# One more value product ahead of the loop, value rounding in two iterations, and another order of splits in a two-layer transformer on eight cores

## The chip, the cores and the metric

The kernel is one launch on the 8 NeuronCores of one Trainium2 chip. The metric is the device time of the slowest core, in microseconds (us). Each core computes 256 of the 2048 rows of the result; the keys and values of all 2048 context rows are computed by every core for itself, so that no core waits for another.

## The reference, cut to what matters

There are two layers over x (4 x 512 rows, width 512), with a context of the same shape. All arithmetic is float32 unless it is said otherwise.

```
x = x + L0_xattn(layernorm(x), ctx)    # 128-blocks of both sides rounded to fp8, then one product
x = x + L0_ffn(layernorm(x), ...)      # top-2 of 8 experts, each a low-rank adapter on a shared
                                       # 512 -> 2048 -> 512 block with a GELU
x = x + L1_xattn(layernorm(x), ctx)    # attention, 16 heads of 32:
    q = fq_sym(q / sqrt(32), per row and head);  k = fq_sym(k, per row and head)
    v = fq_sym(v, per head and column, over all 2048 rows)
    attn = fq_unsigned(softmax(q k^T));  out = attn @ v;  return out @ Wp + bp
x = x + L1_ffn(layernorm(x), ...)      # ternary weights, scaled by 1 / mean(|w|)
# fq_sym: s = max|x| / 127; round(x / s) * s
```

The two facts that the change touches: a value column can be rounded only when its largest entry over all 2048 rows is known, and the ternary weights need the mean of |w| over the whole of w1 and of w2.

## The kernel before, in words

`build_front` computes everything up to the query steps, `build_attention` the second attention, and a last part the second feed-forward. The change is in `build_front` alone. Each engine's program there is written out by hand, in order, and engines meet in semaphores. There is no planner: an engine stands at an instruction until its semaphore is high enough, and everything behind it on that engine stands too.

**The work of the front.** A *value product* (`v_product(i)`, L805) is 4 float32 matmuls that give 128 value columns (group g) of 512 context rows (quarter n), transposed; piece i is group i // 4, quarter i % 4. ScalarE adds the bias and writes it to `VT` (`v_added`, L457). Four pieces make a group, and VectorE rounds a whole group in `v_steps(g)`: largest absolute entry (L584), scale and its reciprocal (L585, L586), multiplication and rounding (L587), and the bf16 steps `VTB` (L590). TensorE then transposes the steps in two halves (`v_transpose`, L818), and ScalarE copies each half out (`v_copied`, L462). A *key product* (`k_product(t)`, L774 to L776 into f_kp) is 12 matmuls of operands split in a high and a low part; VectorE rounds the keys (`k_steps`, L595 to L613), TensorE transposes them (`k_transpose`, L832), ScalarE copies them (`k_copied`, L466).

**The loop.** Sixteen rounds f = 0 to 15, one for each 128 of the 2048 hidden columns. TensorE's order in a round is: `adapter(f, 0)` (L851), `w1(f + 1)` (12 split matmuls for the next round's hidden columns), a value transpose if this is a turn round, a value product if there is one, `k_product(f + 1)`, the other value transpose, a wait for the first GELU, `adapter(f, 1)`, `down(f - 1)`, and `k_transpose(f)`. In this text a round ends at its L832. ScalarE: first GELU (L518), `k_copied(f - 1)`, `v_copied`, `v_added`, the high part of the context tile f + 2, second GELU (L530), `high_w1(f + 2)` (L423, the high part of the weight block), two sums of absolute weights (`abs_sum`, L449, in rounds 0 to 6), the high part of the mix, `high_w2(f + 1)`. GpSimd subtracts each high part to give the low one (L287). VectorE: `k_steps(f)`, the mix of both experts (L722, L723), its low part (L287), and in some rounds `v_steps`.

**What is shared.** Products of values and keys take turns in the two banks of `KP` in the order of the list `KP_USES`; the product that uses a bank waits until the one two places ahead was read (`kp_free`). All transposes and the sums of the weight totals (L930, round 7) take turns in the one bank `KTR` in the order of `TURNS`: each waits until the previous user's result was copied out; for the weight totals, until the semaphore `iw_s` is 1. SyncE loads weight block f + 4 (640 KB) when `down(f)` is done.

Pieces 0 to 6 are computed ahead of the loop, 7 to 11 in rounds 0 to 4, and 12 to 15 after it.

Of the kernel before, what the change touches and what calls it, by code (L numbers as in the profile page):

```python
# [23 lines left out]
ALU = mybir.AluOpType  # L24
ACT = mybir.ActivationFunctionType
AX = mybir.AxisListType.X
# [92 lines left out]
def build_front(nc, c, a, s):  # L119
# [5 lines left out]
    EARLY = 7  # L125
# [3 lines left out]
    V_STEPS_AT = {0: 1, 4: 2}  # L129
    V_TURN_AT = {1: 0, 3: 1, 6: 2}  # L130
    LOOPED = (KB - 1) * NB
    with ExitStack() as ctx:
# [156 lines left out]
        with nc.Block() as block:  # L289
# [131 lines left out]
            def _(act):  # L421
# [37 lines left out]
                def v_copied(i):  # L459
                    g, h = i // 2, i % 2  # L460
                    act.wait_ge(vtr_s, i + 1)
                    act.copy(c["v"][:, 8 * h:8 * h + 8, g * P:(g + 1) * P], blocks(KTR[:, :].bitcast(BF16), P)).then_inc(vi_s, 1)  # L462
# [38 lines left out]
                v_added(5)  # L501
                act.wait_ge(*of_pe("logitsT"))
# [6 lines left out]
                v_added(6)  # L509
# [4 lines left out]
                for f in range(FB):  # L514
# [12 lines left out]
                    if f in V_TURN_AT:  # L527
                        v_copied(2 * V_TURN_AT[f] + 1)
                    act.wait_ge(h_s, f * 2 + 2)
# [3 lines left out]
                    if f + 2 < FB:  # L533
                        high_w1(f + 2)
# [22 lines left out]
            def _(dve):  # L557
# [22 lines left out]
                def v_steps(g):  # L580

# [4 lines left out]
                    st.then(dve.reciprocal(rv[:, g:g + 1], sv))  # L586
# [87 lines left out]
                v_steps(0)  # L674

# [37 lines left out]
                dve.tensor_tensor(TA[:, 1, :], TA[:, 1, :], TA[:, 0, :], ALU.subtract).then_inc(t_s, 1)  # L713
                dve.wait_ge(bk_in, 16)
                for f in range(FB):
                    gelu = GE[:, f % 2, :, :]
                    k_steps(f)
                    dve.wait_ge(g_s, f * 2 + 2)
# [14 lines left out]
                    if f in V_STEPS_AT:  # L733
                        v_steps(V_STEPS_AT[f])
                    if f == MEANS_AT:
                        dve.wait_ge(*of_pe("ffn_w_totals"))
                        st.then(dve.tensor_reduce(wt[:, :], blocks(KTR[:, 0:2 * CHUNKS], CHUNKS), AX, ALU.add))
# [3 lines left out]
                        dve.wait_ge(iw_s, 1)  # L741
# [28 lines left out]
            def _(pe):  # L770
# [120 lines left out]
                v_product(3)  # L891
                v_product(4)
                for j in range(QT):
                    pe.wait_ge(z_s, QT + j + 1)
                    z_transpose(ACC[:, j, :], j, zp_s)
                v_product(5)
# [14 lines left out]
                v_product(6)  # L911
# [5 lines left out]
                last.then_inc(of_pe_s, 1)  # L917
                pe.wait_ge(mk_s, 3 * QT)
# [4 lines left out]
                for f in range(FB):  # L923
                    adapter(f, 0)
                    if f + 1 < FB:
                        w1(f + 1)
# [830 lines left out]
```

## Time and profile before

| | us |
|---|---|
| median of 3 runs | 384.98 (384.34 to 386.02) |
| the profiled execution | 385.58 |
| its span on the slowest core (core 5) | 383.9 |
| spans of the eight cores | 372.6 to 383.9 |
| TensorE busy in the span | 324.9 (85%) |
| VectorE busy | 271.8 (71%) |
| ScalarE busy | 209.2 (55%) |
| GpSimd busy | 156.8 (41%) |

The profile is of one execution on core 5. PE is TensorE's matmuls, PEld its weight loads, DVE VectorE, ACT ScalarE, POOL GpSimd, SPq SyncE's DMA queue. The span is what lies between the first and the last instruction; the execution's own time is 1.7 us longer. The loop of the front runs from 66 to 217 us, the second attention begins at 237 us.

### The profile page before, as it was taken

Reading aid. Unit: us, or ns where it says so; the run is one execution under the profiler, and the core shown is the slowest. Engines: PE = TensorE matmul, PEld = TensorE weight load, DVE = VectorE, ACT = ScalarE, POOL = GpSimd, SP = SyncE. Lnnn points to the kernel's source line nnn. Section 1 sums busy time; section 2 is a strip of 40 time slices with the busy share of each in tenths; the row PEclk is TensorE's granted clock in tenths of the full one; section 3 lists DMA queues with packets and bytes.
Section 4 is the critical chain, followed back from the end, with each engine's and each line's share of the span. In section 5 each row is a group of like instructions: output and inputs, shape, how many; then the busy total and the mean of one; then the engine's idle time right before and its main releaser. Section 6 shows DMA issues by size and latency. Waiting matters only on the chain. (4 is left out here: it accounts for less than half of the span.)

```text
span 383.9 us, 6194 instructions; the slowest of 8 cores (372.6 to 383.9 us)
## 1 busy us (share of the span) xinstructions
PE 324.9 (85%) x2232; PEld 212.0 (55%) x2232; DVE 271.8 (71%) x534; ACT 209.2 (55%) x325; POOL 156.8 (41%) x229
## 2 busy tenths in 40 slices
PE   0497598879999989799999998887888888869796
PEld 0243265546766776677877643345566666653342
DVE  1697996387333754656775756999999999854873
ACT  1143434355654746334533512795999999950661
POOL 1100453233433524445552110466686776853310
PEclk9999898999999989899999999998999999968999
DMA  6999803033335452225230082579688799100001
GB/s 133 285 327 248 239 4 109 1 111 113 131 113 178 178 179 68 70 69 178 81 127 0 15 328 85 242 250 294 228 255 329 231 285 349 39 3 0 0 0 57
DMA packets 17327, 56.94 MB, mean 148 GB/s; under 512 B 2448, under 2 KB 3216, under 8 KB 14224
## 3 DMA queue, kind: packets, MB, share of 16 engines
q1 hardware_dynamic: 17008, 56.01, 44.6%
q10 hardware_dynamic: 288, 0.52, 0.5%
q8 instruction: 18, 0.29, 0.3%
q14 instruction: 13, 0.11, 0.1%
HBM read 55.88 MB, written 0.66 MB: 147 GB/s over the span
## 5 line engine op out<-in xcount | busy, mean ns | idle before, releaser
L1194 DVE CUSTOM_DVE_ANT_0 d_scores<-d_ps,key_scales_bcast 128x1024 f32<-128x1024 f32 x64 | 75.8, 1216 | 2.4 <-issue 0.8
L1142 ACT ACTIVATE d_steps<-d_scores,d_bias,query_scales 128x2048 uint16<-128x2048 f32 x32 | 67.3, 2102 | 5.8 <-POOL d_bias L1118 5.6
L287 POOL TENSOR_TENSOR f_ffn_low<-f_ffn,f_w_high 128x512 fp32r<-128x512 f32 x32 | 44.2, 1381 | 60.6 <-ACT f_w_high L423 60.6
L805 PE MATMUL f_kp<-ctxT,key_scales_bcast 128*128 128x512 f32 x112 | 54.7, 633 | 0.0
L1279 PE MATMUL d_ps<-key_stepsT,query_stepsT 128*128 128x512 bf16 x128 | 38.6, 386 | 12.0 <-DVE d_max L1194 10.7
L1307 PE MATMUL shared_banks<-identb,d_steps 128*128 128x128 bf16 x512 | 36.6, 225 | 5.9 <-DVE d_stepsT L1218 3.8
L722 DVE TENSOR_TENSOR f_mix<-f_gelu,f_ratio_bcast 128x256 f32<-128x256 f32 x16 | 6.8, 424 | 42.5 <-ACT f_gelu L530 42.5
L287 POOL TENSOR_TENSOR f_ctx_split<-ctxT,f_ctx_split 128x512 fp32r<-128x512 f32 x16 | 20.6, 1291 | 37.9 <-ACT f_ctx_split L423 37.7
L1307 PEld LDWEIGHTS shared_banks<-identb,d_steps 128*128 128x128 bf16 x512 | 30.4, 100 | 7.8 <-DVE d_stepsT L1218 5.0
L805 PEld LDWEIGHTS f_kp<-ctxT,key_scales_bcast 128*128 128x128 f32 x112 | 22.0, 205 | 22.7 <-issue 22.5
L1319 PEld LDWEIGHTS d_po<-value_steps,d_stepsT 128*128 128x128 f16 x512 | 20.8, 97 | 14.6 <-DVE d_stepsT L1218 3.7
L774 PE MATMUL f_kp<-f_wk_low_high,f_ctx_split 128*128 128x512 f32 x64 | 28.1, 439 | 0.8 <-DVE f_qk L595 0.8
L530 ACT ACTIVATE f_gelu<-f_ph,f_bias 128x256 f32<-128x256 f32 x16 | 7.6, 475 | 35.7 <-PE f_ph L851 35.7
L776 PE MATMUL f_kp<-f_wk_low_high,f_ctx_split 128*128 128x512 f32 x64 | 26.0, 407 | 0.0
L775 PE MATMUL f_kp<-f_wk_low_high,f_ctx_split 128*128 128x512 f32 x64 | 26.0, 406 | 0.0
L457 ACT ACTIVATE key_scales_bcast<-f_kp,bvT 128x512 f32<-128x512 f32 x12 | 8.2, 687 | 29.7 <-PE f_kp L805 27.2
L373 POOL TENSOR_TENSOR f_rstd<-f_ve,power 128x1 f32<-128x1 f32 x6 | 3.6, 592 | 50.9 <-DVE f_ve L566 50.9
L1135 ACT COPY d_stepsT<-shared_banks 128x512 uint32<-128x512 uint32 x37 | 20.8, 583 | 4.3 <-PE shared_banks L1307 4.3
L774 PE MATMUL f_ph<-f_zT_split,f_w_high 128*128 128x256 f32 x64 | 21.2, 332 | 2.1 <-POOL f_ffn_low L287 1.9
L1319 PE MATMUL d_po<-value_steps,d_stepsT 128*128 128x32 bf16 x512 | 22.1, 178 | 0.1
L1117 POOL TENSOR_SCALAR d_minus_largest<-d_max,d_minus_sq 128x1 f32<-128x1 f32 x32 | 11.9, 371 | 24.8 <-DVE d_max L1194 22.3
L423 ACT CAST f_w_high<-f_ffn 128x512 fp32r<-128x512 f32 x32 | 19.7, 616 | 3.8 <-PE shared_banks L776 3.8
(270 smaller groups left out, 745.2 us busy)
## 6 DMA issues: line engine op xcount, KB each, us to landing
key_scales_bcast<-s_skT SPq DMA_DIRECT2D x16, 1024.0 KB, 6.7
f_ffn<-in_ffn SPq DMA_DIRECT2D x16, 640.0 KB, 4.1
key_scales_bcast<-in_w1T SPq DMA_DIRECT2D x8, 512.0 KB, 5.7
key_scales_bcast<-in_w2T SPq DMA_DIRECT2D x8, 512.0 KB, 5.7
d_w<-in_w1T SPq DMA_DIRECT2D x4, 1024.0 KB, 7.6
d_w<-in_w2T SPq DMA_DIRECT2D x4, 1024.0 KB, 11.7
ctxT<-in_ctxT SPq DMA_DIRECT2D x3, 1024.0 KB, 13.6
ctxT<-in_ctxT SPq DMA_DIRECT2D x4, 256.0 KB, 9.2
```

The source lines that it names most:

```text
L287: return eng.tensor_tensor(out.bitcast(F32R), x, y, ALU.subtract)
L423: return act.copy(to.bitcast(F32R), of)
L774: pe.matmul(out, r(left[0]), r(right[0]), start=start, stop=False)
L775: pe.matmul(out, r(left[1]), r(right[0]), start=False, stop=False)
L776: return pe.matmul(out, r(left[0]), r(right[1]), start=False, stop=stop)
L805: step = pe.matmul(kp(("v", i)), WV[:, g, q, :], CTX[:, NB * n:NB * (n + 1), q, :], start=(q == 0), stop=(q == KB - 1))
L1135: act.copy(PT[:, u, :].bitcast(U32), PP[:, u % SLOTS, :].bitcast(U32)).then_inc(eva_s, 1)
L1142: act.activation(PI[:, j, :], S[:, j, :], ACT.Exp, bias=nb[:, w, j:j + 1], scale=c["sq"][:, w % QT, HG * (w // QT) + j:HG * (w // QT) + j ...
L1194: dve.tensor_tensor_reduce(S[:, j, h * HALF:(h + 1) * HALF], PS[:, u % 2, :], SK[:, head % RING, h * HALF:(h + 1) * HALF], 1.0, -3.0e38, A ...
L1279: last = pe.matmul(PS[:, h, q * 512:(q + 1) * 512], Q[:, w % QT, w // QT, j, :], K[:, w // QT, at:at + 512], start=True, stop=True)
L1307: last = pe.transpose(PP[:, u % SLOTS, t * 64:(t + 1) * 64].bitcast(BF16), PI[:, j, at:at + P].bitcast(BF16), c["identb"][:, :])
L1319: last = pe.matmul(PO[:, w % 2, j, :], PT[:, u, t * P:(t + 1) * P].bitcast(F16), V[:, 8 * h + t, HD * at:HD * (at + 1)], start=(h == 0 and ...
```

## The change: what it does

- **EARLY = 8.** Piece 7 is computed ahead of the loop, and the loop's pieces 8 to 11 fall in rounds 0 to 3, so that group 2 is complete a round sooner. Ahead of the loop TensorE runs pieces 3 to 5 in one go, puts parts of piece 6 between and behind the transposes of z, half of piece 7 ahead of the router's logits and half behind the adapter's product, and takes `w1(1)` out of round 0 and puts it between the transposes of the masks and the product of the ratios.
- **v_steps in two.** `v_largest(g)` is the reduction and the scale, `v_steps(g)` the two long multiplications. Group 0 moves from before the router's scores to behind them, right ahead of the loop. Group 1 was rounded in round 0; now its largest entry is found in round 0 and it is rounded in round 1. Group 2 was rounded in round 4; now round 3 and round 4. The transposes of group 2 move from round 6 to round 5.
- **The bank of the weight sums.** In round 7 VectorE's sum over L930's result now comes right behind `k_steps(7)` and raises `iw_s` itself; before, it came behind the round's mix, and `iw_s` rose three instructions later.
- **The order of splits on ScalarE.** `high_w1(f + 2)` comes ahead of the round's second GELU, not behind it.

```diff
-    EARLY = 7
+    EARLY = 8
...
-    V_STEPS_AT = {0: 1, 4: 2}
-    V_TURN_AT = {1: 0, 3: 1, 6: 2}
+    V_LARGEST_AT = {0: 1, 3: 2}
+    V_STEPS_AT = {1: 1, 4: 2}
+    V_TURN_AT = {1: 0, 3: 1, 5: 2}
...
                 high_ctx(0)
                 v_added(5)
+                v_added(6)
                 act.wait_ge(*of_pe("logitsT"))
...
                 high_w2(0)
-                v_added(6)
+                v_added(7)
...
                     if f in V_TURN_AT:
                         v_copied(2 * V_TURN_AT[f] + 1)
+                    if f + 2 < FB:
+                        high_w1(f + 2)
                     act.wait_ge(h_s, f * 2 + 2)
                     act.activation(GE[:, f % 2, 1, :], PH[:, f % 2, 0:TQ], ACT.Gelu_apprx_tanh, bias=BIAS1[:, f:f + 1]).then_inc(g_s, 1)
                     if f == FB - 1:
                         act.preload_act_table(ACT.Exp)
-                    if f + 2 < FB:
-                        high_w1(f + 2)
...
-                def v_steps(g):
-
+                def v_largest(g):
                     vt, sv = VT[:, g % 2, :], c["sv"][:, g:g + 1]
                     dve.wait_ge(vt_s, NB * (g + 1))
                     st.then(dve.tensor_reduce(av[:, g:g + 1], vt, AX, ALU.max, apply_absolute_value=True))
                     st.then(dve.tensor_scalar(sv, av[:, g:g + 1], 1.0 / QMAX, 1e-8, ALU.mult, ALU.max))
-                    st.then(dve.reciprocal(rv[:, g:g + 1], sv))
+                    st.did(dve.reciprocal(rv[:, g:g + 1], sv))
+
+                def v_steps(g):
+                    vt = VT[:, g % 2, :]
+                    st.settle()
                     st.then(dve.tensor_scalar(vt, vt, rv[:, g:g + 1], ROUND, ALU.mult, ALU.add))
...
-                v_steps(0)
-
...
+                v_largest(0)
+                v_steps(0)
                 dve.wait_ge(bk_in, 16)
                 for f in range(FB):
                     gelu = GE[:, f % 2, :, :]
                     k_steps(f)
+                    if f == MEANS_AT:
+                        dve.wait_ge(*of_pe("ffn_w_totals"))
+                        dve.tensor_reduce(wt[:, :], blocks(KTR[:, 0:2 * CHUNKS], CHUNKS), AX, ALU.add).then_inc(iw_s, 1)
...
                     if f in V_STEPS_AT:
                         v_steps(V_STEPS_AT[f])
+                    if f in V_LARGEST_AT:
+                        v_largest(V_LARGEST_AT[f])
                     if f == MEANS_AT:
-                        dve.wait_ge(*of_pe("ffn_w_totals"))
-                        st.then(dve.tensor_reduce(wt[:, :], blocks(KTR[:, 0:2 * CHUNKS], CHUNKS), AX, ALU.add))
+                        dve.wait_ge(iw_s, 1)
...
-                v_product(3)
-                v_product(4)
-                for j in range(QT):
-                    pe.wait_ge(z_s, QT + j + 1)
-                    z_transpose(ACC[:, j, :], j, zp_s)
-                v_product(5)
+                for i in range(3, 6):
+                    v_product(i)
+                pe.wait_ge(z_s, QT + 1)
+                z_transpose(ACC[:, 0, :], 0, zp_s)
+                v_part(6, 0)
+                pe.wait_ge(z_s, QT + 2)
+                z_transpose(ACC[:, 1, :], 1, zp_s)
+                for q in range(1, KB):
+                    v_part(6, q)
+                for q in range(2):
+                    v_part(7, q)
...
-                v_product(6)
+                for q in range(2, KB):
+                    v_part(7, q)
                 pe.wait_ge(mk_s, 2 * QT)
...
                 last.then_inc(of_pe_s, 1)
+                w1(1)
                 pe.wait_ge(mk_s, 3 * QT)
...
                 k_product(0)
                 for f in range(FB):
                     adapter(f, 0)
-                    if f + 1 < FB:
+                    if 1 < f + 1 < FB:
                         w1(f + 1)
```

## Rows read from the trace of the kernel before

**Rows 1.** Cores: span and mean granted TensorE clock.
```profile
core 1: 372.9 us, clock 0.982
...
core 5: 383.9 us, clock 0.964
```

**Rows 2.** Timeline of PE ahead of the loop: start, us, operation, [idle before, releaser].
```profile
43.66 0.66 PE L867 MATMUL shared_banks<-ident,wp_scaled 128*128 128x128 f32 x4 [2.95 <-DVE wp_scaled L571]
...
53.93 0.29 PE L905 MATMUL shared_banks<-ident,f_logitsT 8*128 8x8 f32 x2
...
60.52 0.40 PE L916 MATMUL shared_banks<-identb,f_mask 128*128 128x128 bf16 x4 [1.24 <-DVE f_mask L696]
...
61.85 0.48 PE L774 MATMUL f_kp<-f_wk_low_high,f_ctx_split 128*128 128x512 f32 x1
...
...
66.52 0.47 PE L774 MATMUL f_ph<-f_zT_split,f_w_high 128*128 128x256 f32 x1
...
68.12 3.60 PE L805 MATMUL f_kp<-ctxT,key_scales_bcast 128*128 128x512 f32 x8
```

**Rows 3.** Timeline of PE in the loop: ends of rounds (L832) and waits.
```profile
74.78 0.39 PE L832 MATMUL f_ktr<-identb,f_qk_steps 128*128 128x128 bf16 x4
...
77.55 0.38 PE L774 MATMUL f_ph<-f_zT_split,f_w_high 128*128 128x256 f32 x1 [1.90 <-POOL f_ffn_low L287]
...
79.86 0.61 PE L818 MATMUL f_ktr<-identb,f_vT_steps 128*128 128x128 bf16 x8 [0.64 <-ACT key_stepsT L466]
...
84.72 0.47 PE L774 MATMUL f_kp<-f_wk_low_high,f_ctx_split 128*128 128x512 f32 x1 [0.76 <-DVE f_qk L595]
...
114.93 0.40 PE L832 MATMUL f_ktr<-identb,f_qk_steps 128*128 128x128 bf16 x4
...
126.32 0.40 PE L832 MATMUL f_ktr<-identb,f_qk_steps 128*128 128x128 bf16 x4
...
136.19 0.40 PE L832 MATMUL f_ktr<-identb,f_qk_steps 128*128 128x128 bf16 x4 [2.11 <-DVE f_qk_steps L613]
...
146.42 0.40 PE L832 MATMUL f_ktr<-identb,f_qk_steps 128*128 128x128 bf16 x4
...
157.88 0.59 PE L832 MATMUL f_ktr<-identb,f_qk_steps 128*128 128x128 bf16 x4 [2.28 <-DVE weight_inverse L740]
...
167.06 0.40 PE L832 MATMUL f_ktr<-identb,f_qk_steps 128*128 128x128 bf16 x4
...
174.67 0.40 PE L832 MATMUL f_ktr<-identb,f_qk_steps 128*128 128x128 bf16 x4
```

**Rows 4.** Windows of core 5: length, busy (x) by engine, PEclk, DMA share, GB/s.
```profile
62.00:66.00 4.00, 4.00 (x12) 3.15 (x12) 1.28 (x4) 1.37 (x2) 0.00 (x0) 0.57 0.69 243
...
236.00:384.00 148.00, 120.98 (x1337) 75.60 (x1335) 124.04 (x236) 107.11 (x126) 79.37 (x158) 0.95 0.51 172
```

**Rows 5.** Timeline of DVE.
```profile
53.60 2.34 DVE L590 TENSOR_SCALAR f_vT_steps<-key_scales_bcast 128x2048 bf16<-128x2048 f32 x1
...
62.89 0.42 DVE L713 TENSOR_TENSOR f_t<-f_t 128x256 f32<-128x256 f32 x1
...
128.01 2.28 DVE L584 TENSOR_REDUCE f_av<-key_scales_bcast 128x1 f32<-128x2048 f32 x1
...
132.03 1.23 DVE L590 TENSOR_SCALAR f_vT_steps<-key_scales_bcast 128x2048 bf16<-128x2048 f32 x1
133.17 0.69 DVE L595 TENSOR_TENSOR f_qk<-f_kp,attention_out 128x512 f32<-128x512 f32 x1
```

**Rows 6.** Timeline of ACT and POOL.
```profile
74.98 0.47 ACT L530 ACTIVATE f_gelu<-f_ph,f_bias 128x256 f32<-128x256 f32 x1 [2.03 <-PE f_ph L851]
75.35 0.62 ACT L423 CAST f_w_high<-f_ffn 128x512 fp32r<-128x512 f32 x1
...
53.59 1.27 POOL L287 TENSOR_TENSOR f_ffn_low<-f_ffn,f_w_high 128x512 fp32r<-128x512 f32 x1 [1.54 <-ACT f_w_high L423]
```

**Rows 7.** DMA issues of the page: tensors, queue, count, KB each, us to landing.
```profile
f_ffn<-in_ffn SPq DMA_DIRECT2D x16, 640.0 KB, 4.1
```

More of the change, by code:

```diff
@@ L740, in _ @@
                         dve.reciprocal(iw[:, :], c["mw"][:, 0:2]).then_inc(iw_s, 1)
-                        dve.wait_ge(iw_s, 1)
+                        dve.wait_ge(iw_s, 2)
                         dve.wait_ge(sg_s, 1)
```

## The prediction, made before the run

> **What bounds the kernel now.** I read the cores first: core 5 has the longest span, core 1 is 11 us shorter and has the higher granted clock [rows 1]. Then TensorE's timeline through the front, because everything after the loop starts when the loop ends. The reader should see two things. A plain round takes 7.61 us (167.06 to 174.67) with no wait in it [rows 3], so from round 8 on the loop is TensorE's own work and nothing on another engine counts. Before that, TensorE waits: 2.95 and 1.24 us ahead of the loop [rows 2]; 1.90, 0.64 and 0.76 us in round 1, 2.11 in round 5, 2.28 in round 7 [rows 3]. And after some waits the granted clock falls to half for about 3.3 us although TensorE is busy: from 62 to 66 us the mean is 0.57 [rows 4]; a round that begins so takes 9.18 us (157.88 to 167.06) in place of 7.61 [rows 3], that is 1.6 us more. I count by the ends of rounds (L832), since the time that the last of them moves is the time that the kernel moves.
>
> **Ahead of the loop.** A value product is 3.60 us busy [rows 2]; for its share of the time I take 3.5: from 68.12 to 74.78 [rows 2, 3] stand one, a key product and two adapters, 6.66 us, and key product and adapter are 3.0 (below). TensorE gets 1.5 products more before the logits, 5.3 us. It is paid by the 2.95 us wait [rows 2], which piece 5 now fills, by a second one of 1.26 us for the other half of z, which piece 6 fills, and by the slow stretch that came behind them (1.7 us): 5.9 us. So the logits come no later, and these products cost nothing; without that cover they would cost their 5.3. VectorE no longer stands in v_steps(0) when the transposed logits are ready at 53.93 + 0.29 = 54.2 [rows 2]; it did until 53.60 + 2.34 = 55.9 [rows 5]. Scores, masks and ratios come 1.6 us earlier: the masks' transposes at 58.9 for 60.52 [rows 2]. w1(1) costs 1.6 us (66.52 to 68.12) [rows 2] wherever it stands; now it fills the time in which VectorE makes the ratios, and with the ratios' product (0.9, 60.95 to 61.85) key product 0 starts at 61.4 for 61.85 [rows 2]. With its adapter it took 66.52 - 61.85 = 4.67 us at a mean clock of 0.57 over 4 us [rows 2, 4], so 0.43 x 4 = 1.7 us were lost; with one wait of 1.4 us ahead of it in place of two I take the full clock, 3.0 us. Product 8 starts at 64.5 for 68.12.
>
> v_largest(0) and v_steps(0) now stand between the scores and k_steps(0). They take 133.17 - 128.01 = 5.16 us [rows 5]; the scores' last instruction ends at 62.89 + 0.42 - 1.6 = 61.7 [rows 5], or 62.2 as it needs the ratios' product, so k_steps(0) starts at 67.4 and frees at 68.1 the bank that key product 1 needs, where TensorE would be ready at 64.5 + 3.5 = 68.0: a tie, and I put 0.6 us for it, a semaphore on either side. Round 0 ends at 64.5 + 6.66 + 0.6 = 71.8 for 74.78: **-3.0 us**.
>
> **Round 1.** high_w1(2) was made at 75.35 behind the second GELU, and TensorE waited 1.90 us for GpSimd's low part [rows 3, 6]. Ahead of the GELU it falls in ScalarE's 2.03 us of idle time [rows 6]: that wait goes. What is late next is the bank: the value transpose at 79.86 waits for k_copied(0), which comes 4.88 us behind the start of the second GELU at 74.98, with two sums, two high parts and a GELU between [rows 3, 6]. One high part less (0.53 to the next start) leaves 4.35. So one wait of about 2.4 us stands where 1.90 and 0.64 stood: I gain only 0.5. The 0.76 us wait for k_steps(1) goes with half of its cause, as v_largest alone is now in round 0: -1.0 with what hangs on it. After round 1: **-4.6**.
>
> **Rounds 2 and 3.** Rounds that follow a value product began w1 0.4 us late behind GpSimd's low part, twice here and once in round 7, and the 0.64 wait repeats in round 3 (0.53). All come from ScalarE's order: -0.9 together, **-5.5**.
>
> **Round 4** loses its value product: 126.32 - 114.93 = 11.39 becomes 7.61 [rows 3], -3.8. But v_largest(2), 2.70 us of the 5.16, now stands ahead of k_steps(4). By the same order of work as in the rows, VectorE ends that at 117.1, when TensorE is ready for the transpose at 117.0: a tie, **-9.2**, and the mix of round 4 comes a microsecond late.
>
> **Rounds 5 and 6** hold the step that I trust least. Before, the full v_steps(2) made k_steps(5) late, hence 2.11 us, and the slow clock after it; the transposes came in round 6. Now they come in round 5, first thing after w1(6), 2.1 us behind the end of round 4, at 119.3. v_steps(2) begins when the mix's low part is out, at 118.8, and takes 5.16 - 2.70 = 2.46 us: 121.3. GpSimd's subtraction for w2 starts in the same moment; L590 took 2.34 us beside such a subtraction (53.60 and 53.59) and 1.23 alone [rows 5, 6]: 1.1 us more, so 122.4. I take that value, as the cases are alike; the other end is nothing. TensorE waits 3.1 us (2.0 without it). Round 5 ends 6.5 us later at 128.9, or 130.5 with the slow clock. The Trainium skill (SBUF — State Buffer, Who interferes with whom) has the ports of VectorE and GpSimd as an exclusive lock, first come first served, which tensor_scalar can take and a reduction never; by it the collision is new here, as the reduction was what stood beside that subtraction before, and the trace's two durations of L590 agree. By it the sum is the one above; were the ports free, 1.1 us less. Round 6 is then plain: 7.6 for 10.23 (136.19 to 146.42) [rows 3]. After it: -9.9, with the slow clock **-8.3**.
>
> **Round 7.** VectorE stood idle between k_steps(7) and the mix, waiting for the GELU; a sum of 16 numbers fits there, and it frees the bank well ahead of the transpose, which L740 (the reciprocal behind the mix) did not. The 2.28 us wait goes, with the 1.6 us of slow clock in round 8 [rows 3]. 157.88 - 146.42 = 11.46 becomes 8.1: -3.3. Round 8: 9.18 becomes 7.6, -1.6. Together with the before: -14.8 without slow stretches, -13.2 with one.
>
> **Slow stretches that replace old ones.** Waits of 2.11 and 2.28 us were followed by one on core 5 [rows 3]; 1.90 us was not. Nor is it every core's lot: the part of its span that a core spends at half clock is twice what its mean lacks to 1, 27.6 us on core 5 and 13.4 on core 1 [rows 1]. The new waits of 2.4 us (round 1) and 3.1 us (round 5) are as long or longer. For the slowest of eight cores I take both: 2 x 1.6 off the gain. Sum: -14.8 + 3.2 = **-11.6 us**.
>
> high_w1 ahead of the GELU can hold the GELU back if the block is late: blocks land 4.1 us after their issue [rows 7], which is at the end of the round before, and the GELU starts 5.6 us after it; 0.6 us of cast fits, with 0.9 to spare. Nothing that the change adds touches the stages behind the loop.
>
> 385.6 - 11.6 = 374.0 for the profiled execution, which was 0.6 above the median: **373.4 us**.
>
> **Rivals.**
> (a) Fewer slow stretches: the 3.1 us wait is 2.0, or the clock holds as it mostly does on core 1. -13.2 to -15: 370 to 372.
> (b) The early stage gives less: the slow clock stays on key product 0 (1.6) and the wait for the bank in round 0 grows. Speaks for it: 1.4 us of idle still ends just before. -8 to -10: 375 to 377.
> (c) No gain in round 5 and on: v_steps(2) or k_steps(4) come so late that the transpose costs what the product gave. VectorE would have to be 4 us behind what its rows give. -5 or so: 380.
> (d) Slower than before: the clock in the stages behind the loop. Over 236 to 384 us its mean is 0.95 [rows 4], and TensorE is busy for 121 of 148 us; a hundredth less costs at most 1.3 us, and the phase in which this stage meets the clock will be a new one. From a mean of about 0.86 down the 11.6 us are eaten up; at 0.84 the time is 373.4 + 11 x 1.3 = 388. Against it: the whole spans of core 1 and core 5 differ by two hundredths only [rows 1].
> (e) The change does not do what it says: the wait in round 7 stays, as VectorE's new sum waits for L930 and the mix behind it. Against it: L930 stands in TensorE's order ahead of key product 8, some 3 us ahead of the GELU on which the mix waits, and the sums of weights that it needs end in round 6. It would keep the 3.9 us: 377.
>
> **How the numbers follow.** Two slow stretches, as forecast: 45%. (a) 27%. (b) 18%. (c) with (e) 5%. (d) 3% slower, and 2% ending within 0.5%. 0.5% (1.9 us) is about what a measurement of this kernel can tell from no change. The range from 369 (no slow stretch, and the early stage a little better) to 378 (all of (b)) leaves out (c), (d) and tails of the others, some 15 to 20%. Faster 0.93, same 0.04, slower 0.03.
>
> **What would show it.** The end of round 0 (L832) at 72, of round 8 at about 152 to 155 on the slowest core for 167.06; no wait above 0.3 us on L832 in rounds 5 and 7; one wait of 2 to 2.5 us on L818 in round 1 released by ScalarE, and one of 2 to 3 us on L818 in round 5 released by VectorE's L590; the 1.90 us behind GpSimd gone. Round 5's wait absent, or one above 4 us, would show that I misplaced VectorE's work; an unchanged end of round 0 that the stage ahead of the loop is not TensorE's. The forecast is wrong if the slowest core's loop ends less than 8 or more than 16 us earlier.

## The result, and the profile after

The changed kernel takes 376.4 us (median of 10 runs, 375.5 to 382.6) against 385.1 us (382.9 to 386.3): a ratio of 0.980, with a 95% interval of 0.976 to 0.984, so 2.0% and 8.6 us faster. That it is faster is clear of the noise; whether the gain is a full 2% the interval leaves open. 373.4 us was forecast. In many of the later executions the cores of a die ran at a granted clock near 0.91 whatever the kernel; what is compared here between kernels is therefore the mean span of the cores whose granted clock was above 0.955. By that measure the kernel before has 379.5 us (84 spans, standard error 0.36) and the changed one 372.1 us (96 spans, 0.36), 7.4 us less; in the job of the last four runs 378.6 and 371.8. The standard errors take the spans as independent of each other. In the experiments below they are 0.5 to 0.8 us, so that a difference of 1 us between two kernels is within the noise.

The cores of the changed kernel's profiled execution (which took 380.6 us, one of its longer ones):

```profile
core 1: 370.1 us, clock 0.989
...
core 2: 367.8 us, clock 0.981
...
core 5: 378.7 us, clock 0.972
```

The spread of the cores hardly changed (367.8 to 378.7 for 372.6 to 383.9), but the slow cores are partly others (before 0, 2, 5 and 7, after 4, 5 and 7), so one core's difference says little. The reader should therefore work with the means over the eight cores. Worked out from the ends of rounds (L832 before, L841 after) of all eight cores:

| mean over eight cores, us (the forecast's terms are from core 5) | before | after | difference | forecast |
|---|---|---|---|---|
| end of round 0 | 71.7 | 68.7 | -3.0 | -3.0 |
| round 1 | 16.0 | 16.2 | +0.2 | -1.6, +1.6 for a slow stretch |
| rounds 2 and 3 | 24.1 | 24.8 | +0.6 | -0.9 |
| round 4 | 11.4 | 8.2 | -3.2 | -3.7 |
| rounds 5 and 6 | 19.8 | 20.6 | +0.8 | +0.9, a slow stretch in it |
| rounds 7 and 8 | 19.8 | 17.0 | -2.8 | -4.9 |
| from the end of round 14 to the end | 171.4 | 171.3 | -0.1 | 0 |
| sum | | | -7.4 | -11.6 |

TensorE's timeline on core 5 after the change (start, us, operation, idle before and what ended it), the answer to [rows 2, 3]:

```profile
56.78 0.40 PE L931 MATMUL shared_banks<-identb,f_mask 128*128 128x128 bf16 x4 [1.41 <-DVE f_mask L699]
...
58.85 0.48 PE L783 MATMUL f_kp<-f_wk_low_high,f_ctx_split 128*128 128x512 f32 x1
...
61.74 0.59 PE L860 MATMUL f_ph<-f_t,f_ffn 128*128 128x256 f32 x2
62.17 3.60 PE L814 MATMUL f_kp<-ctxT,key_scales_bcast 128*128 128x512 f32 x8
65.92 0.48 PE L783 MATMUL f_kp<-f_wk_low_high,f_ctx_split 128*128 128x512 f32 x1 [0.16 <-DVE f_qk L600]
...
69.23 0.39 PE L841 MATMUL f_ktr<-identb,f_qk_steps 128*128 128x128 bf16 x4
...
73.78 0.64 PE L827 MATMUL f_ktr<-identb,f_vT_steps 128*128 128x128 bf16 x8 [1.89 <-ACT key_stepsT L467]
74.23 5.35 PE L814 MATMUL f_kp<-ctxT,key_scales_bcast 128*128 128x512 f32 x8
...
92.38 0.47 PE L783 MATMUL f_kp<-f_wk_low_high,f_ctx_split 128*128 128x512 f32 x1 [1.24 <-DVE f_qk L600]
...
117.97 0.40 PE L841 MATMUL f_ktr<-identb,f_qk_steps 128*128 128x128 bf16 x4
...
125.39 1.02 PE L827 MATMUL f_ktr<-identb,f_vT_steps 128*128 128x128 bf16 x8 [5.12 <-DVE f_vT_steps L595]
...
146.20 0.37 PE L946 MATMUL f_ktr<-weight_sums,ones 128*128 128x16 f32 x2 [1.97 <-ACT key_stepsT L467]
```

Gone are the 2.95 us of [rows 2] and the 1.90, 0.76, 2.11 and 2.28 us of [rows 3]. Key product 0 takes from 58.85 to the adapter at 61.74, 2.9 us in place of 4.4. New are 1.89 us in round 1, 1.24 in round 2 and 5.12 in round 5; in round 7 the sums of the weight totals wait 1.97 us for the bank where they waited 0.61. The value product behind the wait of round 1 is 5.35 us busy and not 3.60; the windows show why (length, busy (x) by engine, PEclk, DMA share, GB/s), to be read beside [rows 4]:

```profile
62.00:66.00 4.00, 3.84 (x11) 1.58 (x10) 3.83 (x7) 0.67 (x2) 0.00 (x0) 1.00 0.02 6
...
73.00:77.00 4.00, 3.21 (x12) 1.70 (x13) 3.83 (x7) 1.65 (x3) 1.14 (x1) 0.65 0.54 201
74.00:78.00 4.00, 4.00 (x13) 1.87 (x10) 3.76 (x9) 1.01 (x1) 0.14 (x1) 0.57 0.35 129
...
236.00:379.00 143.00, 114.82 (x1318) 73.14 (x1317) 118.63 (x227) 105.02 (x124) 78.43 (x156) 0.95 0.54 168
```

From 62 to 66 us the clock is now full; the slow stretch stands at 74 to 78, with the same mean of 0.57, and round 1 took 16.2 us on all eight cores. ScalarE's timeline through rounds 4 and 6 shows something that core 5 did not have before (three other cores had such waits, of at most 0.7 us), waits that a DMA ends:

```profile
114.57 0.62 ACT L424 CAST f_w_high<-f_ffn 128x512 fp32r<-128x512 f32 x1 [0.76 <-DMA f_ffn<-in_ffn]
115.74 0.47 ACT L534 ACTIVATE f_gelu<-f_ph,f_bias 128x256 f32<-128x256 f32 x1 [0.55 <-PE f_ph L860]
118.73 1.06 ACT L450 ACTIVATE key_scales_bcast<-key_scales_bcast 128x1024 f32<-128x1024 f32 x1 [2.52 <-DMA key_scales_bcast<-in_w2T]
...
121.09 0.39 ACT L424 CAST f_mix_split<-f_mix 128x256 fp32r<-128x256 f32 x1
...
140.53 0.62 ACT L424 CAST f_w_high<-f_ffn 128x512 fp32r<-128x512 f32 x1 [3.44 <-DMA f_ffn<-in_ffn]
```

And VectorE and GpSimd in round 5, the answer to [rows 5, 6]:

```profile
121.51 0.42 DVE L288 TENSOR_TENSOR f_mix_split<-f_mix,f_mix_split 128x256 fp32r<-128x256 f32 x1 [2.81 <-ACT f_mix_split L424]
121.85 1.28 DVE L592 TENSOR_SCALAR key_scales_bcast<-key_scales_bcast,f_rv 128x2048 f32<-128x2048 f32 x1
123.17 2.17 DVE L595 TENSOR_SCALAR f_vT_steps<-key_scales_bcast 128x2048 bf16<-128x2048 f32 x1
...
122.07 2.17 POOL L288 TENSOR_TENSOR f_ffn_low<-f_ffn,f_w_high 128x512 fp32r<-128x512 f32 x1 [5.54 <-ACT f_w_high L424]
```

L592 began at 121.85 and kept its 1.28 us. GpSimd's subtraction began in its course and was stretched to 2.17 us; L595 behind it took 2.17 and not 1.23. The two took turns, as the Trainium skill has it (SBUF — State Buffer, Who interferes with whom: the shared ports are an exclusive lock, and the order of issue decides who waits). The price was 0.9 us; 1.1 was forecast.

The same collision costs time at two places where none was forecast. In round 2 `v_steps(1)` on core 5 meets a subtraction that began 0.35 us ahead of it, 2.29 us for 1.28:

```profile
88.09 2.29 DVE L592 TENSOR_SCALAR key_scales_bcast<-key_scales_bcast,f_rv 128x2048 f32<-128x2048 f32 x1
...
87.74 1.55 POOL L288 TENSOR_TENSOR f_ffn_low<-f_ffn,f_w_high 128x512 fp32r<-128x512 f32 x1 [1.97 <-ACT f_w_high L424]
```

In round 4 four cores (1, 3, 4, 7) wait 0.8 to 1.1 us for `k_steps(4)`. On these ScalarE had waited 1.7 to 2.6 us for the weight block; its high part and GpSimd's subtraction then came late and stretched one instruction of `k_steps(4)` by 0.9 to 1.1 us. On the other four the block was 0.5 to 0.8 us late, at most 0.1 us was stretched, and TensorE did not wait. VectorE and GpSimd on core 1:

```profile
117.06 1.29 DVE L603 TENSOR_SCALAR f_key_scales<-f_am 128x16 f32<-128x16 f32 x1
...
117.01 1.29 POOL L288 TENSOR_TENSOR f_ffn_low<-f_ffn,f_w_high 128x512 fp32r<-128x512 f32 x1 [1.09 <-ACT f_w_high L424]
```

And VectorE on core 0:

```profile
114.19 0.18 DVE L603 TENSOR_SCALAR f_key_scales<-f_am 128x16 f32<-128x16 f32 x1
```

### The profile page after: what moved, and what is told of

It reads as the page before. It is cut to its first block and busy times, and to the rows that moved or that the text cites. A ratio compares the mean times of both kernels' runs of the same rounds, so it can differ in the third digit from the quotient of the medians.

```text
span 378.7 us, 6194 instructions; the slowest of 8 cores (367.8 to 378.7 us)
## 1 busy us (share of the span) xinstructions
PE 321.4 (85%) x2232; PEld 208.8 (55%) x2232; DVE 277.3 (73%) x534; ACT 210.1 (55%) x325; POOL 155.9 (41%) x229
## 5 line engine op out<-in xcount | busy, mean ns | idle before, releaser
L288 POOL TENSOR_TENSOR f_ffn_low<-f_ffn,f_w_high 128x512 fp32r<-128x512 f32 x32 | 42.7, 1336 | 63.6 <-ACT f_w_high L424 63.5
L1295 PE MATMUL d_ps<-key_stepsT,query_stepsT 128*128 128x512 bf16 x128 | 39.0, 390 | 12.0 <-DVE d_max L1210 10.6
L730 DVE TENSOR_TENSOR f_mix<-f_gelu,f_ratio_bcast 128x256 f32<-128x256 f32 x16 | 11.4, 713 | 31.2 <-ACT f_gelu L534 31.2
L424 ACT CAST f_w_high<-f_ffn 128x512 fp32r<-128x512 f32 x32 | 19.8, 619 | 19.2 <-DMA f_ffn<-in_ffn 16.4
L783 PE MATMUL f_kp<-f_wk_low_high,f_ctx_split 128*128 128x512 f32 x64 | 27.0, 422 | 1.4 <-DVE f_qk L600 1.4
L785 PE MATMUL f_kp<-f_wk_low_high,f_ctx_split 128*128 128x512 f32 x64 | 25.7, 402 | 0.0
L784 PE MATMUL f_kp<-f_wk_low_high,f_ctx_split 128*128 128x512 f32 x64 | 25.7, 402 | 0.0
L783 PE MATMUL f_ph<-f_zT_split,f_w_high 128*128 128x256 f32 x64 | 20.4, 319 | 0.7 <-POOL f_ffn_low L288 0.6
L1116 POOL TENSOR_SCALAR ctxT<-d_w_rounded 128x512 bf16<-128x512 int16 x32 | 19.6, 612 | 2.7
```

The lines of the kernel that those rows point to most:

```text
L288: return eng.tensor_tensor(out.bitcast(F32R), x, y, ALU.subtract)
L424: return act.copy(to.bitcast(F32R), of)
L783: pe.matmul(out, r(left[0]), r(right[0]), start=start, stop=False)
L784: pe.matmul(out, r(left[1]), r(right[0]), start=False, stop=False)
L785: return pe.matmul(out, r(left[0]), r(right[1]), start=False, stop=stop)
L1295: last = pe.matmul(PS[:, h, q * 512:(q + 1) * 512], Q[:, w % QT, w // QT, j, :], K[:, w // QT, at:at + 512], start=True, stop=True)
```

## The experiments

All are read from the ends of rounds and from the mean span, both of the cores above the same clock, with the standard error of the span in brackets. Before: 379.5. Changed kernel: 372.1.

### Where round 5 loses: the turn of group 2 back in round 6

```diff
-    V_TURN_AT = {1: 0, 3: 1, 5: 2}
+    V_TURN_AT = {1: 0, 3: 1, 6: 2}
```

> The changed kernel with the transposes of value group 2 back in round 6. Theory (TensorE waits in round 5 for VectorE's steps, 2.8 to 5.1 us on the eight cores, plus a slow stretch): the wait on the value transposes goes, k_steps(5) still stands behind v_steps(2) and leaves a wait of 0.5 to 2.6 us on the key transposes of round 5; round 5 falls from 11.6 to 15.5 us to 8 to 10, round 6 rises by 1 to 1.2: 2 to 4 us faster than the changed kernel, 372.5 to 374.5. Rival (the stall only moves to the key transposes, at the same size): no difference, 376.

377.0 us (median of 4) for 376.4, mean span 370.9 (0.6), 1.2 under the changed kernel and not clear of noise. The wait on the value transposes went, and one on the key transposes came, 1.1 to 3.8 us, as v_steps(2) still stands ahead of k_steps(5). Rounds 5 and 6 took 9.74 and 9.85 us (means over the cores) for 13.01 and 7.61: 1.0 us less together, where 2 to 4 were expected. The turn's place is worth little; the stall moves. The rival was nearer than the theory, in the time (376 expected) too.

### Late transfers: the weight halves made small

The loads of w1 and w2 for the sums shrink from 512 to 64 KB each, all but the first two; the sums, and the scales made from them, are then those of other numbers.

```diff
+                    if n >= RA:
+                        sp.dma_start(WA[:, n % RA, 0:P], a["w1T"][0:P, 0:P]).then_inc(wabs_in[n % RA], 16)
```

> The changed kernel with its loads of w1 and w2 for the sums of absolute values cut from 512 KB to 64 KB each, apart from the first two (the sums are then taken over what lies in the buffer; all instructions but the transfers stay). Theory (in rounds of 7.6 us the transfers come late, ScalarE waits for them in order, and the mix's high part, v_steps(2) and the weight totals follow): ScalarE's waits for DMA in rounds 4 and 6 are under 0.3 us, the wait on L827 in round 5 is 2.8 us on all cores in place of 2.8 to 5.1, round 7 takes 8.3 us everywhere in place of 8.3 to 11.3; 3 us faster than the changed kernel, 373 to 374. Rival (the spread between cores comes from the clock): spread and time stay, 376.

Mean span 371.1 (0.5), 1.0 under the changed kernel, which noise can make; four of its five executions have a median of 376.9 us, where 373 to 374 was expected, and the fifth took 402. The theory's 3 us did not come. In single rounds it did better: round 7 took 8.1 us on seven cores and 8.2 on one, for 8.3 to 11.3, and the wait in round 5 was 2.79 us on seven cores and 3.25 on one, for 2.79 to 5.12. TensorE on core 3:

```profile
121.23 1.04 PE L829 MATMUL f_ktr<-identb,f_vT_steps 128*128 128x128 bf16 x8 [2.79 <-DVE f_vT_steps L597]
```

Three things are not as expected. ScalarE still waited 0.6 to 1.4 us for the weight block in round 4 and up to 1.5 in round 6, where under 0.3 was expected; it is the transfers of the sums, not of the blocks, whose lateness reached the wait in round 5. Round 5 still differed between cores, 11.6 us on four of them and 13.0 to 14.6 on the others, all but one with the same wait: that is the slow stretch, there or not, so the spread has both causes, and on the mean round 5 hardly fell (12.8 us for 13.0). And of the 2.5 us by which the loop ended earlier in the profiled execution (round 14 ends at 198.7 on the mean for 201.2) 1.3 are round 7, while 0.6 are round 1, where three cores had no slow stretch this time. The mean span shows 1.0; the stages behind the loop took 173.6 us in that execution for 171.3. Over the runs they take 170.6 to 173.6 with nothing changed in them, so I call that noise and not a loss that I could show.

### The bank: its part undone, and alone

Undone in the changed kernel (and put alone in the kernel before, with the lines turned round):

```diff
                     k_steps(f)
-                    if f == MEANS_AT:
-                        dve.wait_ge(*of_pe("ffn_w_totals"))
-                        dve.tensor_reduce(wt[:, :], blocks(KTR[:, 0:2 * CHUNKS], CHUNKS), AX, ALU.add).then_inc(iw_s, 1)
...
                     if f == MEANS_AT:
-                        dve.wait_ge(iw_s, 1)
+                        dve.wait_ge(*of_pe("ffn_w_totals"))
+                        st.then(dve.tensor_reduce(wt[:, :], blocks(KTR[:, 0:2 * CHUNKS], CHUNKS), AX, ALU.add))
```

> The changed kernel with the sum of the weight totals back behind the mix of round 7 (the bank is freed by the reciprocal). Theory: the 2.3 us wait on the key transposes of round 7 is back, with a slow stretch of 1.6 us on about half of the cores: 2.5 to 4 us slower than the changed kernel, 379 to 380. Rival (round 7 is now bound by late transfers, and the wait hides behind them): within 1 us, 376 to 377.

> The kernel before with one part of the change: the bank of the weight totals is given up by VectorE's sum right behind k_steps(7). Theory (the parts add up by the rounds they touch): round 7 falls from 11.46 us to 9.2, round 8 from a mean of 8.4 to 7.6, nothing else moves; the mean span of the cores falls by 3 us, from 379.4 to 376.4, and the time to 382. Rival (what the loop gains is given back behind it, as the stages there depend on when they start): the end of the loop moves by 3 us, the mean span by under 1.5.

Undone: 381.8 us (median of 8), mean span 374.7 (0.5), 2.5 above the changed kernel, as expected in size. Its wait is back, but smaller. TensorE on core 4:

```profile
144.56 0.38 PE L839 MATMUL f_ktr<-identb,f_qk_steps 128*128 128x128 bf16 x4 [0.79 <-DVE weight_inverse L747]
```

It is 0.77 to 0.79 us on all eight cores, not the 2.28 of [rows 3]: the split ahead of the GELU had already taken 1.5 us off the chain from the GELU to the reciprocal (with the split alone in the kernel before, the wait is 0.78 too). So the wait does not account for the 2.5 us. In the profiled execution round 7 was 1.5 us longer than in the changed kernel, as the weight totals waited up to 2.8 us for the bank, and round 5, which the edit does not touch, 1.1 us; the rest stays open. Alone: mean span 376.1 (0.7), 3.4 under before; rounds 7 and 8 took 9.02 and 7.6 us for 11.46 and a mean of 8.4, as expected: 3.2 us, and what the loop gained came through to the end.

### The split: its part undone, and alone

```diff
-                    if f + 2 < FB:
-                        high_w1(f + 2)
                     act.wait_ge(h_s, f * 2 + 2)
                     act.activation(GE[:, f % 2, 1, :], PH[:, f % 2, 0:TQ], ACT.Gelu_apprx_tanh, bias=BIAS1[:, f:f + 1]).then_inc(g_s, 1)
...
+                    if f + 2 < FB:
+                        high_w1(f + 2)
```

> The changed kernel with the weight block's high part behind the second GELU again. Theory: the 1.90 us wait of TensorE for GpSimd in round 1 is back, but 0.5 us only is lost there, as k_copied(0) came late anyway; 0.4 us of w1 behind GpSimd twice or three times and 0.5 us in round 3 add to it; ScalarE's waits for blocks in rounds 4 and 6 no longer hold back the GELU: 1 to 2 us slower, 377.5 to 378.5. Rival (late blocks ahead of the GELU cost what the order saves elsewhere): no difference or faster, 375 to 376.5.

> The kernel before with one part of the change: the high part of weight block f + 2 ahead of the second GELU. Theory: TensorE's 1.90 us wait for GpSimd in round 1 goes and the wait for the copied keys grows from 0.64 to about 1.9, so that round 1 gains 0.5 us at most and loses up to 1.6 by a slow stretch; rounds 3 and those behind a value product gain 0.3 to 0.5 each, 1.4 together: the mean span 1 to 2 us lower, 377.4 to 378.4. Rival (the order alone is worth what I gave it with the wait gone, 2.4 us and more): 377 or less.

Undone: 378.3 to 379.4 us in three executions (a fourth took 391.6), mean span 373.0 (0.7), 0.8 above the changed kernel, within the noise; the 1.90 us wait for GpSimd in round 1 is back on every core, and round 1 takes 15.0 us on five cores, where no slow stretch follows, for 16.2. That does not show that the order of splits put the slow stretch there: with the changed order and the bank undone, too, five of eight cores had none (14.5 us). Alone: mean span 376.0 (0.7), 3.5 under before, where 1 to 2 were expected and the rival said 2.4 and more. The rounds tell where: round 1 +0.2 (one wait of 2.06 us and a slow stretch, as forecast), rounds 2, 3 and 4 -0.3, -0.5 and -0.3, but round 7 9.97 us for 11.46 and round 8 7.60 for a mean of 8.4. I had not seen that the split also takes part in the wait for the bank.

### The order of the value work alone

The changed kernel without the bank's and the split's part, both as above.

> The changed kernel without the bank's and the split's part, that is the kernel before with the eighth product ahead of the loop, the split rounding and the turn of group 2 in round 5. Theory: 3 us earlier at the end of round 0, 3 us by round 4's product, 1 us lost in round 2 by the wait for k_steps(2), rounds 5 and 6 about even: mean span 4 to 5 us under before, 374.4 to 375.4, so that with 3 for the bank and 1 for the split the parts add up to the 7.6 of the whole. Rival (the parts share a gain): under 373.5.

Mean span 376.1 (0.6), 3.5 under before; 4 to 5 were expected. Rounds 5 and 7 are the costly ones, 11.6 to 14.4 and 11.5 to 14.2 us. Alone the parts give 3.4 (bank), 3.5 (split) and 3.5 (order), 10.4 together; the whole gives 7.4, 3.0 less with a standard error of 1.4. The rounds say where 2.3 of it can be: alone the bank and the split each take the slow stretch of round 8 (0.8 us on the mean), and the split takes 1.5 us of the same wait in round 7 that the bank takes whole; each can be had only once. Transfers that meet the shorter rounds can take the rest, which is not shown.

### VectorE's order mended: the multiplications ahead of the mix

```diff
-    V_STEPS_AT = {1: 1, 4: 2}
-    V_TURN_AT = {1: 0, 3: 1, 5: 2}
+    V_STEPS_AT = {2: 1, 5: 2}
+    V_TURN_AT = {1: 0, 3: 1, 6: 2}
...
                     k_steps(f)
+                    if f in V_STEPS_AT:
+                        v_steps(V_STEPS_AT[f])
```

(and the two lines behind the mix go).

> The changed kernel with the two long multiplications of v_steps moved behind k_steps and ahead of the mix, where VectorE waits for the GELU: group 1 in round 2, group 2 in round 5, its transposes in round 6. Theory (what is lost in rounds 2 and 5 is VectorE's order alone): the 1.25 us wait on key product 3 goes, round 2 takes 11.3 us; rounds 5 and 6 take 7.6 to 8 and 8.8 to 9.2 in place of 13.0 and 7.6 (means): 5 us faster than the changed kernel, mean span 367, time 371. Rival (round 5 is held by ScalarE's waits for transfers in round 4, whatever VectorE does): round 5 stays over 10 us on half of the cores, 374.

Mean span 367.7 (0.5), 4.5 under the changed kernel and 11.8 under before; 367 was expected. Its two fastest executions took 372.7 and 375.0 us (the median of all six was 387.7, against 391.5 for the kernel before in the same job). Round 2 took 11.04 us for 12.52 and round 5 7.61 on every core for 13.0. Round 6 missed: 10.4 to 13.0 us, 11.05 on the mean, where 8.8 to 9.2 were expected, so rounds 5 and 6 together gained 2.0 us and not the 3.4 to 4.2 of the theory. The sum came out by luck: in the profiled execution 0.85 us of its gain are round 1, where four cores had no slow stretch. TensorE on core 0:

```profile
129.57 0.61 PE L827 MATMUL f_ktr<-identb,f_vT_steps 128*128 128x128 bf16 x8 [1.68 <-ACT key_stepsT L467]
```

The mix now comes later, so ScalarE's high part, and behind it on ScalarE the copied keys that hold the bank. It beats both kernels by the mean span, and it settles round 2 and the wait of round 5: what they lost was VectorE's order. In round 2 this includes the collision with GpSimd, which the new place avoids (L592 takes 1.28 us there). The rival, ScalarE's waits for transfers, falls.

### Four more about ScalarE's sums

The changed kernel again, for the same chip; then the mended kernel with the high part of the mix ahead of the sums; the mended kernel with the sums a round later, behind the copied keys; and that move alone in the changed kernel.

```diff
+                    act.wait_ge(mx_s, f + 1)
+                    high(MIXS[:, f % 2, 0, :], MIX[:, :]).then_inc(mh_s, 1)
                     for n in range(EARLY_ABS + f * LOOP_ABS, EARLY_ABS + (f + 1) * LOOP_ABS):
```

(and the same two lines behind the sums go); then

```diff
-    MEANS_AT = 7
+    MEANS_AT = 8
...
                     if f in V_TURN_AT:
                         v_copied(2 * V_TURN_AT[f])
+                    for n in range(EARLY_ABS + (f - 1) * LOOP_ABS, EARLY_ABS + f * LOOP_ABS):
+                        if f >= 1 and n < 2 * CHUNKS:
+                            abs_sum(n)
```

(and the sums behind the second GELU go).

> The changed kernel once more, to stand beside the next three on one chip. Theory (what differs from core to core in rounds 4, 5 and 7 is when transfers land, and what is the same on all is the order of work): round 1 takes 16.2 us or, without a slow stretch, 14.5; round 2 12.52 and round 3 12.24 on every core; round 5 between 11.6 and 15.5; mean span of the cores 371 to 373.

> The kernel with the multiplications of v_steps ahead of the mix (group 1 in round 2, group 2 in round 5, transposes in round 6), and ScalarE's high part of the mix ahead of its two sums of absolute weights. Theory (sums that wait for transfers hold back the mix): rounds 4 to 7 are the same on all cores, but the copied keys still come behind the sums, so the waits on the value transposes in rounds 1 and 6 stay at 1.9 and 1.7 us: mean span 366 to 367.5, against 367.7 without it. Rival (the high part now waits for VectorE's mix where the sums filled the time): 0.5 to 1 us later keys in each round to 6, mean span 369 to 371.

> The same kernel, v_steps ahead of the mix, but with the two sums of absolute weights of each round moved behind the copied keys of the next round, where ScalarE waits for the value product, and the weight totals a round later (round 8). Theory (the copied keys, and through them the bank of the transposes, come late because of the sums): the 1.89 us wait in round 1 and the slow stretch behind it go, round 1 takes 12.5 to 13 us in place of 15.3 (mean), round 6 8.8 in place of 11.05, rounds 7 and 8 together 15.7 in place of 16.6: mean span 5 us lower, 362 to 363, time 366 to 367. Rival (the sums then hold back the second GELU and the weight block's low part): rounds 4 to 7 are 1 us longer each and the mean span is 366 or more.

> The changed kernel with the sums of absolute weights moved as in the one before and the weight totals in round 8, and nothing else. Theory (two causes of their own: ScalarE's sums make the waits of rounds 1 and 7 and 2.1 us or more of the wait in round 5; VectorE's order makes 1.25 us in round 2 and the rest of round 5): round 1 as in the kernel before this one, round 2 still 12.5, the wait in round 5 0.7 us in place of 2.79 and more, round 5 8.5 to 9.5: mean span 7 us under the changed kernel, 364 to 366. Rival (round 5 waits for VectorE whatever ScalarE does): round 5 stays at 11.6, mean span 367 to 368.

Again: mean span 371.8 (0.8); rounds 2 and 3 12.52 and 12.24 us, round 5 13.7 to 15.3, round 1 14.5 or 16.2, all as expected.

High part first: mean span 382.7 (0.8), 15 us slower than without it. The rival had the sign and about a tenth to a fifth of the size (1.3 to 3.3 us). ScalarE on core 5, round 0:

```profile
66.98 0.47 ACT L534 ACTIVATE f_gelu<-f_ph,f_bias 128x256 f32<-128x256 f32 x1 [1.90 <-PE f_ph L860]
68.50 0.41 ACT L424 CAST f_mix_split<-f_mix 128x256 fp32r<-128x256 f32 x1 [1.04 <-DVE f_mix L733]
68.81 1.05 ACT L450 ACTIVATE key_scales_bcast<-key_scales_bcast 128x1024 f32<-128x1024 f32 x1
...
71.78 0.57 ACT L467 COPY key_stepsT<-f_ktr 128x512 bf16<-128x512 bf16 x1
```

ScalarE stands 1.04 us for VectorE's mix, which the sums had filled, and the copied keys come that much later. The waits on value transposes grew to 3.04 us in round 1, 2.36 in round 3 and 4.17 in round 6, with a slow stretch behind most: round 3 took 16.2 us for 12.2.

Sums behind the copied keys, in the mended kernel: mean span 366.5 (0.5), 1.2 under the mended kernel, where 5 was expected. Against the kernel before in its own job it is 12.1 us less, for 11.8 less of the mended kernel in its job, so a gain of the move can't be told from noise. Round 1 fell to 13.55 us with a wait of 0.96 (12.5 to 13 and none were expected) and round 7 to 7.61, with 8.88 in round 8, 16.5 together for 16.6 in the mended kernel, where 15.7 was expected; but 1.26 us on the key transposes came in round 4, 0.60 in round 6 for GpSimd and 1.01 behind it; round 6 stayed at 10.6. So the rival was right in kind. Its median was 385.5 us, that of the kernel before 393.7 in the same job, and none of its executions had all cores above the clock of 0.955, so whether it beats the mended kernel by the clock of a whole run stays open.

The same move alone: mean span 369.1 (0.7), 3.0 under the changed kernel (2.7 in the same job); 7 was expected. TensorE on core 2:

```profile
115.22 0.40 PE L841 MATMUL f_ktr<-identb,f_qk_steps 128*128 128x128 bf16 x4 [1.26 <-DVE f_qk_steps L618]
...
120.31 0.86 PE L827 MATMUL f_ktr<-identb,f_vT_steps 128*128 128x128 bf16 x8 [2.79 <-DVE f_vT_steps L595]
```

The wait in round 5 is 2.79 us again, with ScalarE's sums out of the way and no wait of ScalarE for a transfer in round 4. That is the number of the order itself: TensorE leaves round 4 when k_steps(4) is done, and from that instruction on VectorE has the mix, its low part and both multiplications to do, the second again stretched to 2.17 us by GpSimd, while TensorE has one adapter and w1(6). The rival was right that the wait stays (round 5 took 13.2 us, not its 11.6), and the theory that the sums made 2.1 us of it falls.

## Why the prediction was right, and where it was not

The sign and the place came out; the sum was too large, 11.6 us for 8.6, and the time missed by 3 us, inside the range. Some steps came out by their mechanism, one by luck, and two failed.

**Ahead of the loop** the number came out, -3.0 us at the end of round 0 on the mean, but partly by luck. The rows were core 5's. There, from the logits to the end of round 0, the kernel before took 20.85 us, slow clock included, and so it did on cores 0, 2 and 3; but it took 17.8 on cores 1 and 4 and 18.8 on 6 and 7, which had no slow clock in it. After the change it is 17.4 to 17.5 us on all eight: 3.35 less on core 5, 2.1 less on the mean. The other 0.9 of the mean is that the logits come earlier, where the prediction had them no later although its own sum left 0.6 (5.9 us of cover for 5.3). On core 5 the end of round 0 came 5.6 us earlier, of which 1.6 are that this execution reached the products earlier. The mechanisms themselves held: the products were hidden, the masks' transposes came after one wait of 1.4 us, key product 0 ran at the full clock, and key product 1 waited 0.16 us for k_steps(0), not the 0.6 that I set.

**Round 1** held, with the causes that were named: the 1.90 us for GpSimd went, one wait for the copied keys stood in its place (1.89 us for 2.4), and a slow stretch followed, on all cores in this execution. That was not sure: in the profiled executions of other kernels that keep this order three to six of eight cores had it.

**Round 2** is the step that failed in kind. I put v_steps(1) into round 1 and only asked what left round 0. Behind ml(1) it takes 3.5 us (L592 2.29, L595 1.23), with k_steps(2) and then key product 3 waiting for the bank: 1.24 us on every core, and round 2 grew by 1.15 where I had -0.4. Of the 3.5 us, 1.0 is the collision with GpSimd, which I had asked about in round 5 alone. The kernel with the multiplications ahead of the mix showed it: the round fell to 11.04.

**Round 4** gained 3.2 for 3.7: k_steps(4) was no tie on every core but up to 1.1 us late on four, by the collision with a subtraction that a late block had delayed.

**Rounds 5 and 6** held: a wait of 2.79 us where no transfer was late (3.1 were forecast), a collision of 0.9 us (1.1), slow stretches on part of the cores, and +0.8 us for the +0.9 that was in the sum. That the same wait was 5.12 us on core 5, and 3.3 on the mean, was not in it: ScalarE's waits for transfers. The slow stretch was taken for every core and came on some, so the two sizes in part make up for each other.

**Rounds 7 and 8** were mis-sized: -2.8 for -4.9. Of the 2.1 us, 1.3 are round 7 (9.4 for 8.1), which small transfers brought back to 8.1, and 0.8 are an error of method: the 1.6 us that round 8 lost before were core 5's, and half of the cores had lost nothing there (the mean was 0.8). I took a term from the slowest core where its neighbours had none.

**The transfers** were weighed and let off with 0.9 us to spare, from the page's median of 4.1 us [rows 7]. After the change the landings of the blocks on core 5 between 90 and 170 us were 3.8 to 6.9 us with a median of 4.3 (before 3.7 to 5.3, median 4.1), and the halves for the sums, for which I had no term, took 5.3 to 8.1 (before 5.1 to 7.5). Over all eight cores the landings hardly changed: the blocks' median is 4.1 us for 4.0 and the longest 6.9 for 5.8, the median of the second weight's halves 6.2 both times. So it is not shown that the transfers became slower; a round without a value product leaves 3.8 us less for the same 1.6 MB.

**The signs that the prediction named** did not all come. The wait for k_steps in rounds 5 and 7 was gone, and so were the 1.90 us behind GpSimd. But round 8 ended at 159.6 us on the slowest core and not at 152 to 155, the wait of round 5 was above 4 us on core 5, and the last key transposes of the loop began 7.5 us earlier on the slowest core (216.97 to 209.48), under the 8 us below which the prediction called its forecast wrong. The loop of the slowest core gained less than was summed, by rounds 2, 5 and 7.

**What lies behind the loop** held: 171.4 and 171.3 us, clock 0.95 and 0.95. Of the rivals, (b) gives the time nearest to the measured one (375 to 377), but not by its mechanism; (d) had nothing for it.

What stays open: why a slow stretch follows a wait on some cores and not on others, what makes up the 2.5 us of the bank's part beyond its wait of 0.78, and whether the kernel with the sums behind the copied keys is the fastest.

## What to carry to other kernels

When work moves from one round to the next on an engine that is not the bound, ask what is first in line behind it in the new place, and put it where that engine already waits: the same 2.5 us of multiplication cost 1.2 to 2.8 us behind the mix and nothing ahead of it in those rounds (of the 5.4 us that round 5 gained, round 6 lost 3.4). Where two engines share ports, ask also what a shifted instruction now stands beside: each such meeting cost about 1 us here. Parts that shorten one wait don't add up: 3.4, 3.5 and 3.5 us alone were 7.4 together. And when rounds are made shorter, size the slowest landing and not the median against the new length, and take each term as a mean over the cores before it goes into a sum.

## What the runs showed of the hardware

Waits of TensorE under 2 us can be followed by the lower of the two clocks (1.2 GHz of 1.2 and 2.4): after the 1.89 us in round 1 the granted clock was 0.57 over 4 us on core 5, and round 1 took 16.2 us on all eight cores, while 14.5 us, the round without it, was seen in other executions with the same wait. A 640 KB block landed in 3.6 to 5.8 us in the kernel before and in 3.5 to 6.9 in the changed one, between 90 and 170 us on all eight cores, with medians of 4.0 and 4.1. A `tensor_scalar` that met a GpSimd subtraction took 0.9 to 1.1 us more (2.34, 2.29, 2.17 for 1.23 to 1.28, and 1.29 for 0.18), and a subtraction that came second took 2.17 for 1.27; in each case the one that came second was the longer.
